# Second layer norm's subtract and multiply on GpSimd instead of VectorE, in a fused attention and mixture-of-experts kernel

### Which function is being tuned?

```python
def _layernorm(x, axis=-1, eps=1e-05):
    m = jnp.mean(x, axis=axis, keepdims=True)
    v = jnp.var(x, axis=axis, keepdims=True)
    return (x - m) / jnp.sqrt(v + eps)

# cross attention
q, k, v = _split_heads(q_in @ Wq.T), _split_heads(mem @ Wk.T), _split_heads(mem @ Wv.T)
attn = jax.nn.softmax(einsum('bhqd,bhkd->bhqk', q, k) / sqrt(D_HEAD), axis=-1)
out = merge_heads(einsum('bhqk,bhkd->bhqd', attn, v)) @ Wo.T
...
# experts
logits = xt @ Wg
gates = softmax(logits)             # the best two, their places in each expert, capacity C
h = gelu(einsum('ecd,edf->ecf', xe, W1) + b1[:, None, :], approximate=False)
ye = einsum('ecf,efd->ecd', h, W2) + b2[:, None, :]
out = ye[idx1, pos1] * (w1 * keep1)[:, None] + ye[idx2, pos2] * (w2 * keep2)[:, None]
...
x = x + xattn(_layernorm(x), ctx)
x = x + ffn(_layernorm(x))
```

### What does the change do?

GpSimd does the four subtract-and-multiply operations of the second layer norm, right after its inverse root and ahead of its store of the rows; VectorE no longer does them inside the attention. In the tail, after the last sequence, VectorE keeps them.

```diff
-H2_SLOTS = [(7, 2), (7, 3), (8, 0), (8, 1)]
...
                             if (j, qt) in GATE_SLOTS:
                                 gates(b, GATE_SLOTS.index((j, qt)))
-                            elif (j, qt) in H2_SLOTS:
-                                second_norm(b, H2_SLOTS.index((j, qt)))
...
+            def second_norm(n):
+
+                pool.wait_ge(ln2_rs, n)
+                pool.sem_inc(pool_step, 1)
+                for i in range(QT):
+                    last = g.tensor_scalar(h2[:, i, :], x1[:, i, :], mv2[:, i, 0:1], r2[:, i:i + 1],
+                                           ALU.subtract, ALU.mult)
+                last.then_inc(ln2, 1)
+
...
                 if kind != FIRST:
                     inverse_root(mv2, r2, ln2_stat, ln2_rs, b)
                 if kind != FIRST:
+                    second_norm(b)
                     keep(b)
                 split(b, 1, kind)
```

### What did one profiled run look like?

One profiled execution on the slowest core, in us unless ns is written; L12 is line 12 of the kernel. 1 busy time (PEld: TensorE's weight loads), 2 busy tenths in 40 slices (PEclk: granted clock), 3 DMA queues, 4 the chain that ended last, 5 costly groups with the idle time before them and its releaser, 6 DMA issues. The chain is left out here.

```text
span 1211.1 us, 23455 instructions
## 1 busy us (share of the span) xinstructions
PE 1056.8 (87%) x7072; PEld 734.4 (61%) x7073; DVE 765.4 (63%) x1453; ACT 770.9 (64%) x1478; POOL 576.4 (48%) x718
## 2 busy tenths in 40 slices
PE   3288899999998989899888508999999999999996
PEld 1133344344443434435333308999999999999996
DVE  2177677777876788777762234666666565656663
ACT  1047877767777687777766005676766667676764
POOL 5104132452523526254321445666666666676752
PEclk9769999998998999999976658999999999999999
DMA  7829194482944929467671802254453222232320
GB/s 194 101 54 157 58 134 164 82 167 74 120 160 78 173 81 121 151 84 183 223 222 41 236 13 40 54 140 105 86 143 48 32 48 37 39 46 41 47 29 1
DMA packets 61539, 121.25 MB, mean 100 GB/s; under 512 B 12725, under 2 KB 31101, under 8 KB 59893
## 3 DMA queue, kind: packets, MB, share of 16 engines
q1 hardware_dynamic: 32580, 65.54, 29.3%
q0 software_dynamic: 28736, 53.71, 18.1%
q10 hardware_dynamic: 144, 1.05, 0.2%
HBM read 59.97 MB, written 36.75 MB: 80 GB/s over the span
## 5 line engine op out<-in xcount | busy, mean ns | idle before, releaser
L856 DVE TENSOR_REDUCE negmax<-psMax 128x2 f32<-128x1024 f32 x256 | 310.0, 1222 | 103.5 <-PE psMax L486 98.0
L703 ACT ACTIVATE probs<-psT 128x512 f32<-128x512 f32 x512 | 286.6, 600 | 72.7 <-PE psT L500 67.7
L500 PE MATMUL psT<-Qs,Ks 51*128 51x512 f32 x512 | 213.5, 487 | 37.2 <-ACT probs L703 24.3
L661 PE MATMUL psMax<-XT,W1cur 128*128 128x256 f32 x1872 | 233.4, 285 | 1.4 <-DVE XT L1133 1.4
L676 PE MATMUL psT<-Ws,hT 128*128 x1872 | 233.6, 284 | 0.0
L661 PEld LDWEIGHTS psMax<-XT,W1cur 128*128 128x128 f32 x1872 | 229.6, 194 | 1.8 <-DVE XT L1133 1.8
L486 PE MATMUL psMax<-Ks,Qs 51*128 51x512 f32 x512 | 208.1, 491 | 23.3 <-DMA Qs<-zrows 17.9
L676 PEld LDWEIGHTS psT<-Ws,hT 128*128 128x128 f32 x1872 | 226.6, 191 | 0.0
L818 ACT ACTIVATE hg<-psMax,bcur 128x256 f32<-128x256 f32 x312 | 143.9, 474 | 128.1 <-PE psMax L661 121.6
L1157 DVE TENSOR_TENSOR hT<-hg,hT 128x512 fp32r<-128x512 f32 x156 | 108.1, 693 | 133.9 <-ACT hT L810 133.9
L500 PEld LDWEIGHTS psT<-Qs,Ks 51*128 51x128 f32 x512 | 85.7, 196 | 166.6 <-ACT probs L703 116.1
(11 more groups left out here) (171 smaller groups left out, 1080.9 us busy)
## 6 DMA issues: line engine op xcount, KB each, us to landing
wparts<-wsplit POOLq DMA_DIRECT2D x16, 1024.0 KB, 5.6
Ws<-wparts SPq DMA_DIRECT2D x10, 1024.0 KB
raw<-W POOLq DMA_DIRECT2D x16, 512.0 KB, 6.9
Qs<-Qhi SPq DMA_DIRECT2D x32, 256.0 KB
Ks<-Khi SPq DMA_DIRECT2D x32, 256.0 KB
Ws<-wparts SPq DMA_DIRECT2D x12, 512.0 KB
Ws<-W SPq DMA_DIRECT2D x5, 1024.0 KB
xA<-x SPq DMA_DIRECT2D x9, 512.0 KB, 3.7
```

The lines of the kernel that those rows point to most:

```text
L500: nc.tensor.matmul(psT[:, hh % 2, :], Ks[rows, q, 2 * g + hh // 2, kt * P:(kt + 1) * P].bitcast(F32R), Qs[rows, q, 2 * g + hh // 2, :].bit ...
L661: last = nc.tensor.matmul(psMax[:, f // 2, half], W1cur[:, w, k, f * P:(f + 1) * P].bitcast(F32R), XT[:, a, k, :].bitcast(F32R), start=(k ...
L703: nc.scalar.activation(probs[:, j % 2, hh, :], psT[:, hh % 2, :], ACT.Exp, scale=SCALE).then_inc(exp_rd, 1)
L856: v.tensor_reduce(both[:, :, QT * (pair % 2) + qt], psMax[:, 2 * (qt % 2):2 * (qt % 2) + 2, :], AX, ALU.max, negate=True).then_inc(max_rd, 1)
```

### How long did it take before?

| what | before |
|---|---|
| time, median of 3 runs | 1217.76 us (1216.66 to 1219.38) |
| the profiled execution, its own time | 1212.58 us |
| its span | 1211.1 us |
| its mean granted TensorE clock | 0.924 |
| TensorE (PE) busy | 1056.8 us (87%) |
| ScalarE (ACT) busy | 770.9 us (64%) |
| VectorE (DVE) busy | 765.4 us (63%) |
| GpSimd (POOL) busy | 576.4 us (48%) |

### What happened to the run time?

New time over old: 1.0232, so slower.

The time after is 1246.92 us (median of 4 runs, 1244.71 to 1247.68), beside 1218.57 us before (median of 4, 1216.66 to 1219.74): a ratio of 1.0232, 95% interval 1.02 to 1.0265, so 28.4 us slower. The profiled execution of after took 1247.68 us (span 1245.8 us, mean granted clock 0.899). That of before, 1212.58 us at a clock of 0.924, was 6 us under its median; that of after is the slowest of its four. So differences of the two traces are some us too large: they differ by 35 us, the medians by 28.4 us.

A forecast was written before the change was run, and what follows sets the result against it. TensorE's in-order wait for the last normed tile was taken to set the time: 1.5 us later, less 0.2 us won back, leaves 1.3 us in each of seven sequences, 9 us, giving 1226.5 us (range 1220 to 1231 us).

The forecast's parts named there:

- The later end of the norm: Second norm in attention: GpSimd's tiles would end at 337.37 us, 1.5 us later, and TensorE's in-order queue stands still.
- VectorE's relief: Steps 7 and 8: four VectorE operations, about 0.4 us each, removed; idle time there, so removal alone brings nothing.
- The 11.6 us of VectorE's norm: VectorE's norm time; were half given back beyond the stall, the time would be about 1212 us.
- Something won back, 0.2 us a sequence: In attention, ScalarE catches up during the stall, so TensorE waits less for exponentials: 0.2 us a sequence.
- the sum: TensorE's added waiting for the second norm: 1.3 us in each of seven sequences, 9 us in all.
- a higher granted clock: Rival with earlier maxima: higher TensorE clock (mean 0.924) swallows the stall, about 1212 us; faster by over 0.2%: 0.07.

### Why was the prediction wrong?

**What the change did to the time.** It made TensorE pause for about 2 us in each of seven sequences, where it had paused for about 0.5 us, and behind that pause TensorE's granted clock fell from 1.00 to 0.50. In the two traces TensorE's idle time between the first and the last second norm grew by 10.3 us and its busy time, for the same matmuls, by 21.4 us (454.00 to 475.39 us). The median grew by 28.4 us, so about a third is the pause and most of the rest is work at the lower clock. From the pause's start to the end of the gate's logits, six of the seven sequences took about 9.0 us where they had taken 6.0 us, the last 9.3 us where it had taken 8.0 us: 19 us in all, of which 10.9 us are the pause and 8 us slower work right behind it. The remainder, about 9 us of the median's growth, lies elsewhere in the sequences; it goes with a lower clock there, but no run isolates it.

**The later end of the norm: right.** It was said that the normed rows come 1.5 us later, because GpSimd's four operations take 4.84 us behind the root. They took 4.83 us, and the wait grew from 0.50 to 1.96 us in the sequence from which that was worked out.

**VectorE's relief: right as far as it was tested.** It was said that four operations fewer bring nothing on VectorE. With two of the four on GpSimd and no pause left, the kernel took 1218.78 us beside 1218.81 us before. The 11.6 us of VectorE's norm that the prediction named also held the tail's four operations, which stayed on VectorE.

**Something won back, 0.2 us a sequence: wrong, but small.** It was said that TensorE would wait less for ScalarE's exponentials. Those waits stayed at 21.9 us (21.6 before), and TensorE's idle time grew by 10.3 us against the 9 us in the sum.

**The step that failed: the sum took TensorE's work behind the pause as unchanged, and the clock was named only as a help.** The sum held 1.3 us of waiting in each of seven sequences, 9 us, and nothing for slower work. The clock came in only as a way to a faster kernel: a higher granted clock might swallow the stall. The runs show the opposite sign: behind a pause of 1.96 us the clock fell to half, and eight rows of the products with the values took 1.90 us instead of 1.07 us. That is the term missing from the sum: of the 28.4 us, some 18 us are not idle time, and 12.3 us went away when the pause was filled with matmuls. The Trainium skill's page "TensorE: Matmul & The Clock Gate" (section "What's actually happening") says that the throttled state is the default and that activity lifts it. By that rule a pause can cost clock and not raise it, and the trace agrees: 1.00 ahead of the pause and 0.50 behind it. The same page of the Trainium skill (section "HAM oscillation — how this bites in real kernels") tells of a wait that comes back with every tile and makes each tile start slow again. The waits told of there are about 3 to 5 us long; here the trace shows a fall in seven of seven sequences behind pauses of 1.96 to 2.26 us.

**How it was told apart.** Six matmuls put into the pause, with the transposes as late as after the change, brought 1234.63 us: 12.3 us came back by keeping TensorE at work. With the whole norm on VectorE, only later, so that the pause was 2.09 us, the kernel took 1242.80 us, a ratio of 1.0225 (1.0176 to 1.0274) beside the change's 1.0232 (1.02 to 1.0265): the pause costs that without any of the norm on GpSimd. With GpSimd's part cut by 48 columns, so that the pause was 1.73 us, it took 1236.94 us, near the 1235.03 us of a late norm on VectorE with 1.76 us; its ratio of 1.0169 (1.0112 to 1.0226) lies too near the change's to settle anything alone.

**What stays open.** With the pause filled, 15.8 us over the kernel before were left, of which about 7 x 1.5 = 10 us are the delay of the transposes, by an estimate from the 1.5 us. The rest goes with a mean clock of 0.910, where the 13 runs of before have 0.914 at the median: the clock still fell later in the sequences, and what decides those falls was not isolated. A cost of GpSimd's own of up to about 0.7% (an estimate from the intervals of the change and of the pause of 2.09 us, which is 0.12 us longer than the change's) is not ruled out. Nor is it shown why one pause of 1.76 us brings a fall and the next does not.

### What carries over to other kernels?

Before work moves to an idle engine, compare when its result is ready with when the in-order consumer asks for it: here a norm that ended 1.5 us later was enough, while half of that work on the same idle engine, early enough, cost nothing that could be measured (a ratio of 1.0014, 0.9986 to 1.0042). A pause of TensorE is priced by its length and by the granted clock behind it, so read the clock in short stretches behind the pauses that the kernel already has; if the pause cannot go, work that fits into it can be worth having even when its result is thrown away (12.3 us here, compared with leaving the pause).

### What did the runs show of the hardware that was not expected?

Executions of one and the same kernel differ, and the granted clock goes with their time. Among the 13 runs of before, the fastest, 1210.09 us, had a mean clock of 0.926 and the slowest, 1223.57 us, one of 0.909: 13.5 us for 0.017. By that the two profiled executions, 0.924 and 0.899, would differ by an estimated 20 us with the clock; TensorE's busy time grew by 21.4 us.

A difference of 0.33 us in a pause seems to cost more than its own length. With the norm on VectorE both times, seven pauses of 1.76 us gave 1235.03 us, seven of 2.09 us gave 1242.80 us: 7.8 us, where the pauses themselves differ by 7 x 0.33 = 2.3 us. Behind the shorter ones the clock fell in three of seven sequences, behind the longer ones in six. The two kernels ran on different chips, and the intervals of their ratios (1.0071 to 1.0184, 1.0176 to 1.0274) just overlap.

The clock also falls where TensorE shows no pause. After the change, behind 1.95 us of the gate's logits, these short stretches follow:

```profile
350.00:352.00 2.00, 2.00 (x18) 1.98 (x20) 1.61 (x4) 0.93 (x2) 0.00 (x0) 0.99 0.11 43
352.00:354.00 2.00, 2.00 (x12) 0.52 (x12) 1.07 (x2) 1.09 (x2) 1.41 (x3) 0.50 0.00 0
```

TensorE is busy for 2.00 of 2.00 us in both, and the clock goes from 0.99 to 0.50. So here the profile's busy share alone does not tell where the clock holds.
